# One normaliser and one pair of transposed buffers for all later stages, and a merged opening

## The edit

The opening block is removed; its loads and transposes stand inside the first attention, where they turn over five PSUM banks and not two, and the first q block is projected and rotated by itself (on VectorE). One `Norm` object and one pair `s.xT` serve the three later stages; the tile counters run on from stage to stage (`b`, `B + b`, `2 * B + b`). The last batch of the first FFN and of the second attention does what the others do for the next batch, with batch 0 of the next stage as its next (`rows_of` takes `b % B`). The low part of `wq_sum` moves from GpSimd to VectorE. The last FFN normalises in place, without the copies of GpSimd (`norm_keep`), and its loops are unrolled. In the first FFN `h32` is replaced by `silu` in place, `q_w` and `q_abs` have three slots instead of two, and the scale of a step's second piece is computed before the low part of h.

```diff
 
+            def load_x(b):
+                sp.dma_start(s.x[:, QT * b:QT * (b + 1), :],
+                             s.x_d[b].rearrange("(t p) d -> p t d", p=P)).then_inc(x_in[b], 16)
+
+            sp.dma_start(s.ident[:], s.ident_d).then_inc(ident_in, 16)
+            load_x(0)
             sp.dma_start(raw_w, s.wqkv_d[0]).then_inc(raw_in, 16)
+            sp.dma_start(rope_x[:, 0:2 * P], s.window_d).then_inc(const_in, 16)
             sp.dma_start(cos[:], s.cos_d).then_inc(const_in, 16)
             sp.dma_start(sin[:], s.sin_d).then_inc(const_in, 16)
             sp.dma_start(sink[:], s.sink_d).then_inc(const_in, 16)
             sp.dma_start(lut[:], s.lut_d).then_inc(const_in, 16)
-            sp.dma_start(rope_x[:, 0:2 * P], s.window_d).then_inc(const_in, 16)
+            for b in range(1, B):
+                load_x(b)
             sp.dma_start(idx[:], s.idx_d[0]).then_inc(idx_in, 16)
             stack_keys(0, 0)
-            stack_queries(1, 0)
+            lo, hi = slice(0, HD), slice(HD, P)
+            sp.wait_ge(first_lo, 1)
+            for to, of in ((qs[lo, 0, :], first_h[lo, :]), (qs[hi, 0, :], first_l[lo, :]),
+                           (qs[lo, 1, :], first_h[hi, :]), (qs[hi, 1, :], first_l[hi, :])):
         @block.tensor
         def _(pe):
+            def turn_x(b, tiles=range(KT)):
+                if tiles[0] == 0:
+                    pe.wait_ge(x_in[b], 16)
+                for kt in tiles:
+                    n = KT * b + kt
+                    if n >= nturn:
+                        pe.wait_ge(xt_lo, n - nturn + 1)
+                    for t in range(QT):
+                        last = nc.tensor.transpose(turn_banks[n % nturn][:, P * t:P * (t + 1)],
+                                                   s.x[:, QT * b + t, P * kt:P * (kt + 1)], s.ident[:])
+                    last.then_inc(xt_ready, 1)
+
+            def project_first():
+                cols = slice(COLS["q0"], COLS["q0"] + P)
+                return mm3(nc, s.S[:, 0, :], [(wq[0][:, i, cols], wq[1][:, i, cols]) for i in range(KT)],
+                           [(xT_hi[:, i, 0:L], xT_lo[:, i, 0:L]) for i in range(KT)])
...
-            pe.wait_ge(window_cast, 2)
+            pe.wait_ge(ident_in, 16)
+            turn_x(0)
             pe.wait_ge(raw_lo, 1)
+            pe.wait_ge(xt_lo, KT)
             project("kv", 0, 0, 12)
+            project_first().then_inc(rope_m, 1)
+            turn_x(1)
             pe.wait_ge(rope_in, 1)
             transpose_v()
+            for b in range(2, B):
+                turn_x(b)
+            pe.wait_ge(window_cast, 2)
             pe.wait_ge(v_done, 1)
-            project("q0", 0, 0, 12)
+            pe.wait_ge(xt_lo, KT * B)
...
+            weight_rest(1, raw_w, wq[0][:], wq[1][:])
             pool.wait_ge(const_in, 16 * 5)
-            weight_rest(1, raw_w, wq[0][:], wq[1][:])
             rotate(0, slice(0, HD))
             rope_rest(0, slice(0, HD))
-            rotate(1, slice(0, P))
-            rope_rest(1, slice(0, P))
+            pool.wait_ge(rope_lo, 1)
+            for count in (rope_cos, rope_sin, rope_r, rope_lo):
+                pool.sem_inc(count, 1)
             pool.wait_ge(lut_diff, 1)
...
+            turned_high(0, (0, 1))
             weight_split(1, raw_w, wq[0][:])
+            turned_high(0, (2, 3))
             act.wait_ge(const_in, 16 * 5)
             nc.scalar.copy(window[:], rope_x[:, 0:2 * P]).then_inc(window_cast, 1)
             nc.scalar.copy(ident_bf[:], s.ident[:]).then_inc(window_cast, 1)
+            act.wait_ge(window_cast, 2)
             rope_evacuate(0, None)
+            act.wait_ge(rope_m, 2)
+            nc.scalar.copy(first_x, s.S[:, 0, :]).then_inc(rope_in, 1)
+            turned_high(1)
             rope_split(0, slice(0, HD))
-            rope_evacuate(1, 1)
-            rope_split(1, slice(0, P))
+            act.wait_ge(rope_hi, 1)
+            act.sem_inc(rope_hi, 1)
+            act.wait_ge(first_r, 1)
+            nc.scalar.copy(first_h, first_x).then_inc(first_hi, 1)
+            for b in range(2, B):
+                turned_high(b)
...
+            turned_low(0)
+            rope_swap(0, slice(0, HD))
+            dve.wait_ge(rope_in, 2)
             dve.wait_ge(const_in, 16 * 5)
+            stand(s, dve)
+            nc.vector.stream_shuffle(first_s, first_x, SWAP16).then_inc(rope_sh, 1)
+            nc.vector.tensor_tensor(first_x, first_x, cos[:], ALU.mult).then_inc(first_cos, 1)
+            dve.wait_ge(rope_sh, 2)
+            nc.vector.tensor_tensor(first_s, first_s, sin[:], ALU.mult).then_inc(first_sin, 1)
+            dve.wait_ge(first_cos, 1)
+            dve.wait_ge(first_sin, 1)
+            nc.vector.tensor_tensor(first_x, first_x, first_s, ALU.add).then_inc(first_r, 1)
+            turned_low(1)
+            v_split(0, 0)
+            dve.wait_ge(first_hi, 1)
+            nc.vector.tensor_tensor(first_l, first_x, first_h.bitcast(F32), ALU.subtract).then_inc(first_lo, 1)
+            for b in range(2, B):
+                turned_low(b)
             pairs = lut[:].rearrange("p (j two) -> p j two", two=2)
             nc.vector.tensor_tensor(lut_step[:], pairs[:, :, 1], pairs[:, :, 0], ALU.subtract).then_inc(lut_diff, 1)
-            rope_swap(0, slice(0, HD))
-            v_split(0, 0)
-            rope_swap(1, slice(0, P))
...
-                sp.wait_ge(q_cast, q + 1)
+                if q >= 4:
+                    sp.wait_ge(q_cast, q - 3)
...
-            act.sem_inc(q_cast, 4)
             act.wait_ge(blocks_in, 16)
             nc.scalar.copy(blocks[:], q_raw[:, 0, 0:P]).then_inc(blocks_cast, 1)
 
-            def batch(b, after):
+            def batch(b):
                 for it in range(IT):
                     w = width(it)
                     act.wait_ge(gate_ready, IT * b + it + 1)
+                    if IT * b + it > 0:
+                        act.wait_ge(h_lo, IT * b + it)
                     nc.scalar.activation(silu[0:w, :], s.T[0:w, it % 2, :], ACT.Silu).then_inc(silu_done, 1)
                     act.wait_ge(h_done, IT * b + it + 1)
-                    nc.scalar.copy(h[0][0:w, it % 2, :], h32[0:w, :]).then_inc(h_hi, 1)
-                    if after and it == IT - 1:
+                    nc.scalar.copy(h[0][0:w, it % 2, :], silu[0:w, :]).then_inc(h_hi, 1)
+                    if it == IT - 1:
                         transpose_scalar(s, n, xT, b + 1, act)
                     for q in pieces_of(b, it):
                         act.wait_ge(q_in[q % 4], 16 * (q // 4 + 1))
-                        act.wait_ge(q_done, q + 1)
-                        nc.scalar.copy(q_w[:, q % 2, :], q_raw[:, q % 4, :])
-                        nc.scalar.activation(q_abs[:, q % 2, :], q_raw[:, q % 4, :], ACT.Abs).then_inc(q_cast, 1)
+                        if q >= Q_SLOTS:
+                            act.wait_ge(q_done, q - Q_SLOTS + 1)
+                        nc.scalar.copy(q_w[:, q % Q_SLOTS, :], q_raw[:, q % 4, :])
+                        nc.scalar.activation(q_abs[:, q % Q_SLOTS, :], q_raw[:, q % 4, :], ACT.Abs).then_inc(q_cast, 1)
                     if b == 0 and it + 2 < IT:
                         weight_split(it + 2)
-                    if after and it == NORM_IT + 1:
+                    if it == NORM_IT + 1:
                         norm_scalar(s, n, b + 1, act)
 
             weight_split(0)
             weight_split(1)
             norm_scalar(s, n, 0, act)
             transpose_scalar(s, n, xT, 0, act)
-            batch(0, True)
-            for b in range(1, B - 1):
-                batch(b, True)
-            batch(B - 1, False)
+            for b in range(B):
+                batch(b)
 
         @block.vector
         def _(dve):
-            dve.sem_inc(q_scaled, 1)
-            dve.sem_inc(q_done, 2)
-
-            def batch(b, after):
-                def quantise(q):
-
-
-
-                    par = q % 2
-                    a, t = q_abs[:, par, :], q_t[:, par, :]
+            def batch(b):
+                def scale(q):
                     dve.wait_ge(q_sum, q + 1)
                     nc.vector.tensor_scalar(q_scale[:], s.M[:, 0:QP], 1.0 / GROUP, QUANT_MIN,
                                             ALU.mult, ALU.max).then_inc(q_scaled, 1)
-                    dve.wait_ge(q_scaled, q + 2)
+
+                def quantise(q):
+                    par = q % 2
+                    a, t = q_abs[:, q % Q_SLOTS, :], q_t[:, par, :]
+                    dve.wait_ge(q_scaled, q + 1)
                     if q >= 2:
                         dve.wait_ge(q_out[par], 16 * (q // 2))
                     nc.vector.scalar_tensor_tensor(t, q_scale[:], 0.5 + 2.0 ** -9, a,
@@ -1264,38 +1286,41 @@
                     dve.wait_ge(q_step, 4 * q + 3)
                     nc.vector.tensor_tensor(t, t, a, ALU.add).then_inc(q_step, 1)
                     dve.wait_ge(q_step, 4 * q + 4)
-                    nc.vector.scalar_tensor_tensor(t.bitcast(U16), q_w[:, par, :].bitcast(U16), 0x8000, t.bitcast(U16),
```

(144 more changed lines are left out.)

130 lines of the change are left out of this document (41 added, 89 removed).

## What the kernel has to compute

```python
x = L0_attn_x
x = _layernorm(x + _L0_attn_ref(x, L0_attn_W_qkv, L0_attn_W_out, L0_attn_s), axis=-1)
x = _layernorm(x + _L0_ffn_ref(x, L0_ffn_lut, L0_ffn_gate_idx, L0_ffn_up_idx, L0_ffn_down_idx), axis=-1)
x = _layernorm(x + _L1_attn_ref(x, L1_attn_W_Q, L1_attn_W_K, L1_attn_W_V, L1_attn_W_O), axis=-1)
x = _layernorm(x + _L1_ffn_ref(x, L1_ffn_w_gate_up, L1_ffn_w_proj), axis=-1)
```

## The kernel as it stood

| | before |
|---|---|
| time, median of 3 (lowest to highest) | 2679.62 us (2678.33 to 2682.93) |
| the profiled execution's own time | 2679.94 us |
| its span | 2678.2 us |
| TensorE matmul busy | 2465.7 us (92%) |
| VectorE / ScalarE / GpSimd busy | 1972.1 / 1567.1 / 1271.9 us |
| TensorE busy, granted clock, 0 to 70 us | 32.27 us, 0.80 |
| TensorE busy, granted clock, 1810 to 1870 us | 41.86 us, 0.81 |
| TensorE busy, granted clock, 2250 to 2310 us | 39.44 us, 0.77 |
| TensorE busy, granted clock, 1655 to 1765 us | 107.82 us, 1.00 |

### Its profile

The page is one execution under the profiler, slowest core; times in us unless marked ns, Lnnn a source line. Parts: engine busy times, 40 slices in busy tenths (PEclk is TensorE's granted clock), DMA queues, the critical chain, the costliest instruction groups (busy, mean ns, idle before and its releaser), DMA issues. The chain is left out here.

```text
span 2678.2 us, 37510 instructions
## 1 busy us (share of the span) xinstructions
PE 2465.7 (92%) x12364; PEld 1913.1 (71%) x12364; DVE 1972.1 (74%) x3273; ACT 1567.1 (59%) x3725; POOL 1271.9 (47%) x1109
## 2 busy tenths in 40 slices
PE   4899999999999999999968899996899997899997
PEld 3677777777777777777756677775777786687886
DVE  2888889888888888888867778875677666434544
ACT  2777777777777777777753333332676664532331
POOL 2777777767767777677652201001121120345443
PEclk7999999999999999999998999997999999899999
DMA  3222222222222222222222222212332330200000
GB/s 113 64 52 60 68 54 70 51 57 64 60 64 56 61 63 64 56 52 72 56 86 88 79 65 67 64 51 82 71 78 52 69 72 20 72 18 16 16 1 32
DMA packets 109899, 157.79 MB, mean 59 GB/s; under 512 B 15120, under 2 KB 55568, under 8 KB 109200
## 3 DMA queue, kind: packets, MB, share of 16 engines
q1 hardware_dynamic: 109712, 155.47, 21.6%
HBM read 59.86 MB, written 19.01 MB: 29 GB/s over the span
## 5 line engine op out<-in xcount | busy, mean ns | idle before, releaser
L832 DVE TENSOR_TENSOR b_pT_lo<-T,b_pT_hi 128x512 fp32r<-128x512 f32 x512 | 329.1, 684 | 66.3 <-ACT b_pT_hi L707 63.8
L783 DVE TENSOR_REDUCE b_mx<-S 128x2 f32<-128x1024 f32 x256 | 312.2, 1219 | 63.6 <-PE S L438 63.6
L676 ACT ACTIVATE b_probs<-S,b_nm 128x512 f32<-128x512 f32 x512 | 351.0, 699 | 0.0
L707 ACT CAST b_pT_hi<-T 128x512 fp32r<-128x512 f32 x512 | 274.3, 587 | 41.1 <-PE T L452 38.0
L452 PE MATMUL T<-ident,b_probs 128*128 128x128 f32 x2048 | 270.3, 275 | 21.3 <-ACT b_probs L676 18.5
L452 PEld LDWEIGHTS T<-ident,b_probs 128*128 128x128 f32 x2048 | 235.5, 141 | 74.7 <-ACT b_probs L676 48.8
L469 PE MATMUL O<-b_pT_hi,b_v 128*128 128x512 f32 x512 | 214.8, 419 | 14.6 <-DVE b_pT_lo L832 13.2
L504 POOL TENSOR_TENSOR b_rope_x<-b_rope_x,b_cos 128x512 f32<-128x512 f32 (+1 forms) x98 | 162.9, 1662 | 128.0 <-DVE b_rope_s L811 127.9
L469 PE MATMUL O<-b_pT_lo,b_v 128*128 128x512 f32 x512 | 201.6, 394 | 0.0
L438 PE MATMUL S<-b_kl,b_qs 128*128 128x512 f32 x512 | 181.8, 436 | 0.0
L329 PE MATMUL M<-xT_hi,b_wq_hi 128*128 128x512 f32 x392 | 163.8, 418 | 15.0 <-POOL b_wq_lo L555 11.8
(11 more groups left out here) (255 smaller groups left out, 7170.9 us busy)
## 6 DMA issues: line engine op xcount, KB each, us to landing
b_qs<-b_rope_h SPq DMA_DIRECT2D x130, 128.0 KB, 2.3
b_qs<-b_rope_l SPq DMA_DIRECT2D x130, 128.0 KB, 2.3
d_q_raw<-in_w_ternary SPq DMA_DIRECT2D x96, 128.0 KB, 2.2
b_idx<-in_idx SPq DMA_DIRECT2D x33, 260.0 KB, 2.7
b_kh<-b_rope_h SPq DMA_DIRECT2D x66, 128.0 KB, 2.3
b_kl<-b_rope_l SPq DMA_DIRECT2D x66, 128.0 KB, 2.3
w<-b_wsel SPq DMA_DIRECT2D x32, 260.0 KB, 2.0
e_kh<-e_hi SPq DMA_DIRECT2D x64, 128.0 KB, 2.4
```

The lines of the kernel that those rows point to most:

```text
L676: last = nc.scalar.activation(probs[:, h % 2, t, :], s.S[:, 2 * ((st - 1) % 2) + i, :], ACT.Exp, bias=nm[:, h % 2, t:t + 1], scale=SCALE, ...
L707: nc.scalar.copy(pT[0][:, i, :], s.T[:, i, :]).then_inc(t_hi, 1)
L783: nc.vector.reduce_max(mx[:, st % 2, :], s.S[:, 2 * (st % 2):2 * (st % 2) + 2, :], AX.X).then_inc(mx_done, 1)
L832: nc.vector.tensor_tensor(pT[1][:, i, :], s.T[:, i, :], pT[0][:, i, :].bitcast(F32), ALU.subtract).then_inc(t_lo, 1)
```

## Measured

Change in run time: -2.4%.

The kernel after takes 2615.57 us (median of 4 runs, 2614.35 to 2616.12), before 2680.32 us (4 runs, 2678.33 to 2682.93): ratio 0.9757, 95% interval 0.974 to 0.9774. It is 64.8 us faster where 35.5 us were forecast, and outside the range of 2631 to 2658 us.

A forecast was written before the change was run, and what follows sets the result against it. TensorE was taken to bound most of the kernel, with waits at the opening and stage borders. Savings of 16 + 8 + 7.5 + 4 = 35.5 us gave 2644 us, range 2631 to 2658 us.

The forecast's parts named there:

- Opening: Start of kernel: weights asked for beside x, first projection about 17 us, first scores about 43 us; about 16 us saved.
- Border to the second attention: First FFN to second attention: batch 0 prepared in last FFN batch, q projection earlier; 11 us saved, 3 given back: 8.
- Border to the last FFN: After second attention: TensorE starts at about 2280.5 us, not 2292.07; 11.5 us saved, about 4 given back: 7.5.
- the third slot and the earlier scale take some 4 us: Inside first FFN: some 4 us off TensorE's 19.8 us of waits for the quantiser's scale.
- dropped copies and unrolled loops off the path: 0: Dropped copies on GpSimd and unrolled loops: claimed to be off the path, 0 us.
- The rival I named: 44 FFN steps: ScalarE and VectorE wait mutually, 1 us each; last batches lose border gains; near 2690 us; slower 0.03.

## Looking back

### Why the prediction was wrong

The direction and the borders were forecast rightly; 64.8 us were gained where 35.5 were forecast. The main cause of the measured gain is not one piece but five: the opening and the two borders, as foreseen, the quantiser, foreseen at a quarter of its size, and the place of the tiles in SBUF, not foreseen. The last two, 18.4 and 15.2 us where 4 and nothing were forecast, are the main cause of the miss. The opening gave 21.3 us. The two borders gave 10.6 and 13.0 us. The quantiser gave 18.4 us: with its part of the change put back alone the kernel took 2633.97 us instead of 2615.57. The place of the tiles in SBUF gave 15.2 us: with 64 unused bytes put between the transposed x and the weights, and nothing else changed, it took 2630.73 us. Against them stand the work moved into the last batches and what overlaps.

- Opening, forecast 16 us. The mechanism held: the weights are asked for at once, and VectorE's last low part of x releases the first unit. The size was off: the first scores came 21.3 us earlier. The first projection was forecast at 17 us and came at 14.37; the first scores were forecast at 43 us and came at 37.93, 2.4 us behind the end of VectorE's last subtraction.
- Border to the second attention, forecast 11 us less 3: the gap shrank by 10.6 us (17.74 to 7.09). Of this the first scores kept some 8.5: TensorE now waits 2.3 us for the K weights' low part.
- Border to the last FFN, forecast 11.5 us less 4: the gap shrank by 13.0 us (19.25 to 6.24), while the second attention grew by 4.8 us although its matmuls were closer together. From the first transposes of its last batch to its last ones it took 83.8 us against 77.7, 6.1 us more. The give-back was there and a little larger than forecast.
- First FFN, "the third slot and the earlier scale take some 4 us" of the 19.8 us for which TensorE waits for the quantiser's scale: this is the step of the sum that failed most, a mis-sized term, and the forecast gave no reason for the 4. With the slots, the order and `h32` put back the kernel was 18.4 us slower (15.8 to 22.2, by the kernel it is compared with), and in the trace the stage was 19.2 us longer, 15.3 of it idle time of TensorE. Of the 17 waits, which sum to 19.8 us, 5 with 8.1 us were left after the change: the short ones were gone and the three long ones had shrunk. The remaining 4 us are not resolved; matmuls at the lower of the two clock levels are not the reason, as the full-width matmuls that began 300 ns or more apart without a wait between them were 117 with the old quantiser and 120 with the new. The total of a wait row is the size to reckon with, not a fraction of it picked without a reason.
- Last FFN, "dropped copies and unrolled loops off the path: 0". Right of both, and yet the stage lost 6.0 us. Its idle time was 1.9 us before and 2.1 after; its matmuls came 3.7 ns closer. With the gap of 64 bytes this stage took 386.69 us, against 386.10 before and 380.10 after.
- What was missing from the sum altogether: the change moves every large tile of three stages, and so the distance between the operands of their matmuls. Before, the weights and the transposed x lay 224 bytes modulo 256 apart in the first FFN and the second attention and 192 in the last FFN; after, the distance is 0 in all three, and these 512-column matmuls at full clock started 227 to 230 ns apart instead of 232 to 233. The down products of the last FFN went from 192 to 224 and did not gain (231.5 and 233.0 ns). With 64 bytes between weights and transposed x, and no instruction changed, the kernel took 2630.73 us, 15.2 us more. The first theory, that the start address modulo 64 counts, fell: with all later tiles moved by 32 bytes the kernel took 2611.82 us. The kernel before, with four gaps of 32 bytes and no instruction changed, gained 7.4 us (ratio 0.997, 0.9959 to 0.9981): its matmuls came closer in the two stages where the distance became 0 modulo 256 and not in the third, where it stayed at 192. In its profiled execution the first FFN was only 1.9 us shorter for some 7 us of closer matmuls, with 1.8 us more idle time of TensorE beside the old quantiser; whether the gains of placement and quantiser overlap there in general is not shown.
- The rival I named, that silu in place and the reordered scale make ScalarE and VectorE wait on each other, 1 us a step, did not slow the kernel. ScalarE did wait longer for VectorE's product of silu and up, 144.1 us in 44 steps against 93.3 with the quantiser's part put back, about 1 us a step; but its waits for a free slot fell from 148.3 to 40.7 us, and neither silu nor h stands among TensorE's waits in that stage.

The pieces cannot simply be added: 21.3 + 10.6 + 13.0 + 18.4 + 15.2 is 78.5 us against 64.8. About 7 us went to the last batch of the second attention (4.8 net, and 2.2 hidden by the closer matmuls), 1.9 us to the transposes that moved into the first FFN, and 1.2 us to the first attention. The last 3 to 4 us are not resolved; the medians of the kernel before differed by some 3 us between the series of runs, and the gains of quantiser and placement may overlap in the first FFN.

"TensorE: Matmul & The Clock Gate" of the Trainium skill says, under "Back-to-back issue gap", that an isolated gap of 512 columns is about 216 ns at full clock. The spacing here was 227 to 233 ns at full clock, so the traces agree only roughly. The same section puts a sustained stream of weight loads and matmuls of 512 columns at about 131 ns each. This kernel is such a stream, and its traces do not agree: no kind of 512-column product here had a mean below 226.9 ns, and the measurement decides. The same page says, under "Step-by-step: what each phase is for", that weights and moving operand have two independent read ports, so that loading weights does not steal bandwidth from a running matmul. Here each matmul was paired with a weight load, and the distance of the two addresses changed the spacing by some 5 ns; no run shows whether the ports have to do with it.

### What to carry to other kernels

Where a change moves buffers, compare the mean duration of matmul groups that did not change: here 395 ns against 390 for the same products was worth 15 us in 2600. When TensorE streams full-width matmuls, each with its own weight load, try the tiles of weights and moving operand a multiple of 256 bytes apart; an unused tile does it. For a helper chain threaded between matmuls (here the quantiser), take the whole row of TensorE's waits on it as what a deeper buffer can win (19.8 us in the row, 16 to 22 us won), and test a slot and a reordering together, since each can hide the other.

### What the runs showed of the hardware

- Full-clock fp32r matmuls of 128x128 by 512 columns, each after its own weight load, started 227 to 229 ns apart, in the two FFNs, where the start addresses of stationary and moving operand differed by a multiple of 256 bytes, and 231 to 233 ns apart at 192 or 224 bytes modulo 256. Whether 128 would do was not tried, nor why it is so. The absolute address did not matter (moves of 32 and 64 bytes: 228.1 and 228.0 ns).
- The rule does not reach the first attention: its operands also lie a multiple of 256 bytes apart, and the spacing there was about 231.5 ns on average in every kernel. By product it was 228 to 229 ns for the first score products (high part of k), about 231 for the projections, 230 to 231 for the output products and 234 for probabilities times values. What keeps it up there was not tried and stays open.
- The granted clock of a short stretch varied between executions of the same instructions: before the first scores it was 0.98, 0.98, 0.98, 0.90, 0.89, 0.88 and 0.82 in seven kernels with the new opening, and 0.80 and 0.93 in two with the old. The first scores of the seven came within 0.6 us of each other all the same.
